# TensorE signals once a pass in the pair stage of a recurrent, gated mixture of experts, and ScalarE and VectorE take up a pair in another order

### Which function is being tuned?

```python
xn = layernorm(x)
# branch 1: layernorm again, recurrence of 16 states, output projection, gate, residual
u = xn1 @ Ws.T + bs + xn1 @ Wi.T + bi
h[t] = tanh(h[t-1] @ A.T + u[t])                  # over 2048 steps
s = (h @ Wo.T + bo) * sigmoid(xn1 @ Wg.T + bg) + xn
# branch 2: experts of width 128, 4 of 16 for each row, and a shared one
w = 2.5 * top4(sigmoid(xn @ gate_w.T) + gate_b)   # chosen scores, scaled to a sum of 1
y = sum_e w[e] * ((silu(xn @ w1[e].T) * (xn @ w3[e].T)) @ w2[e].T)
g = silu(y + shared_expert(xn))
out = x + s * g
```

### What does the change do?

TensorE had four semaphores for a pair stage's results: after the first products (`pair_gu`), the transposes (`pair_ht`), the second products (`pair_down`), and the output projection (`mix_mm`); and `sh_down` for the shared expert. Now it increments one, `pair_pass`, with the last instruction of each pass (`sh_down` stays for the units behind the pairs). All who waited for one of the five now wait for the end of the pass that holds the work. ScalarE's order in a pass was SiLU of pair n+1, split of pair n, eviction of y of pair n-3; it becomes SiLU of n+1, eviction of n-3, split of n+1. VectorE's order was product of n+1, low half of n, copy of the transposes of n-1; it becomes copy of n-1, product of n+1, low half of n+1. The copy of the scan's flag moves from slot 50 to slot 51 on TensorE and VectorE.

```diff
--- before.py
+++ after.py
@@ -351,8 +351,8 @@
                                                     sem("experts_mm"))
         sh_up_g, sh_up_u, gate_mm, u_t = sem("sh_up_g"), sem("sh_up_u"), sem("gate_mm"), sem("u_t")
         state_b_mm, gate_b_mm = sem("state_b_mm"), sem("gate_b_mm")
-        scan_mm, flag_mm, mix_mm, sh_down = sem("scan_mm"), sem("flag_mm"), sem("mix_mm"), sem("sh_down")
-        pair_gu, pair_ht, pair_down = sem("pair_gu"), sem("pair_ht"), sem("pair_down")
+        scan_mm, flag_mm, sh_down = sem("scan_mm"), sem("flag_mm"), sem("sh_down")
+        pair_pass = sem("pair_pass")
 
 
         fb_sum, fb_state, fb_next, fb_copied, fb_end_act, fb_end_dve = (
@@ -372,7 +372,7 @@
         SCAN0 = [6, 24]
         SHIFT = {21: 0, 48: 1}
         OUT_SLOT = 43
-        CHECK, FALLBACK, PARTS = 50, 54, 55
+        CHECK, FLAG, FALLBACK, PARTS = 50, 51, 54, 55
         UNIT_PAIR = tuple(40 + 10 * c // 3 for c in range(10))
         STATES_SLOT = 86
         RANK_SLOT = {6: 4, 21: 5, 36: 6}
@@ -386,6 +386,9 @@
         def mix_place(slot, offset):
             return MIX_SLOT.get(slot - offset)
 
+        def mix_pass(c):
+            return next(slot for slot, unit in MIX_SLOT.items() if unit == c) // SLOTS
+
         def scan_place(slot):
             for p in range(2):
                 at_ = slot - SCAN0[p]
@@ -414,6 +417,10 @@
             first, width = xb_at(n) * PW // 2, PW // 2
             stages = range(first // WH, (first + width - 1) // WH + 1)
             return [max(w for w in range(E + 1) if w % STAGES == i) for i in stages]
+
+        def passed_after(n):
+
+            return n + 2
 
         def y_landed(n):
             return 16 * (n // YS_RING + 1)
@@ -471,7 +478,7 @@
                 if n < XB_RING:
                     eng.wait_ge(w_lo, max(under(n)) + 1)
                 if n >= XB_RING:
-                    eng.wait_ge(pair_gu, n - XB_RING + 1)
+                    eng.wait_ge(pair_pass, passed_after(n - XB_RING - 1))
                 if n in PHASE_PAIR:
                     for batch in PHASE_BATCHES[PHASE_PAIR.index(n)]:
                         eng.wait_ge(x_slotted[batch], 16 * TOPK * BT)
@@ -856,14 +863,14 @@
                             gu[:, j * 2 * F:(j + 1) * 2 * F], x_blk[:, xb_at(n), px, k, j * P:(j + 1) * P],
                             weights_of(b, pw * WH + k * 2 * F, pw * WH + (k + 1) * 2 * F),
                             start=i == 0, stop=i == len(steps) - 1)
-                mm.then_inc(pair_gu, 1)
+                return mm
 
             def pair_h(n):
                 eng.wait_ge(pair_lo, n + 1)
                 for q in range(4):
                     t = eng.transpose(HT[n % UP_BANKS][:, q * P:(q + 1) * P], h_parts[:, n % INNER_RING, q // 2, q % 2, :],
                                       ident_h[:, :])
-                t.then_inc(pair_ht, 1)
+                return t
 
             def pair_y_down(n):
                 yp, hT = YP[n % 2], hT_at[n % INNER_RING]
@@ -878,7 +885,7 @@
                             yp[:, j * D:(j + 1) * D], hT[:, j, ph, :],
                             weights_of(PAIRS[n] + j, pw * WH + WG, pw * WH + WG + W2),
                             start=i == 0, stop=i == 2)
-                mm.then_inc(pair_down, 1)
+                return mm
 
             def u_transpose():
                 eng.wait_ge(u_scaled, 2)
@@ -934,9 +941,8 @@
                     eng.wait_ge(mix_gated, c)
                 for j in range(FT):
                     n = c * FT + j
-                    mm = eng.matmul(SP[0][:, j * D:(j + 1) * D], H_rows[0:HK, n * P:(n + 1) * P], outw_rows[0:HK, :],
-                                    start=True, stop=True)
-                mm.then_inc(mix_mm, 1)
+                    eng.matmul(SP[0][:, j * D:(j + 1) * D], H_rows[0:HK, n * P:(n + 1) * P], outw_rows[0:HK, :],
+                               start=True, stop=True)
 
             def shared_down(c):
                 if c == 0:
@@ -952,7 +958,8 @@
                     for i, (ph, pw) in enumerate(SPLIT3):
                         mm = eng.matmul(SP[1][:, j * D:(j + 1) * D], sh_hT[:, ph, n * P:(n + 1) * P],
                                         w_shared[:, pw * WH + WG:pw * WH + WG + W2], start=i == 0, stop=i == 2)
-                mm.then_inc(sh_down, 1)
+                if c >= len(UNIT_PAIR):
+                    mm.then_inc(sh_down, 1)
 
             def beside(slot):
                 if slot == 1:
@@ -966,7 +973,7 @@
                     scan_step(*place)
                 if slot in SHIFT:
                     scan_shift(SHIFT[slot])
-                if slot == CHECK:
+                if slot == FLAG:
                     scan_check()
                 if slot == FALLBACK:
                     general_recurrence()
@@ -976,17 +983,18 @@
                     shared_down(c)
 
             gates(NB - 1, 1)
-            pair_up(0)
+            pair_up(0).then_inc(pair_pass, 1)
             for n in range(PASSES_OF_PAIRS):
                 beside(SLOTS * n)
                 if n + 1 < NPAIR:
-                    pair_up(n + 1)
+                    last = pair_up(n + 1)
                 beside(SLOTS * n + 1)
                 if 0 <= n - H_BEHIND < NPAIR:
-                    pair_h(n - H_BEHIND)
+                    last = pair_h(n - H_BEHIND)
                 beside(SLOTS * n + 2)
                 if n >= DOWN_BEHIND:
-                    pair_y_down(n - DOWN_BEHIND)
+                    last = pair_y_down(n - DOWN_BEHIND)
+                last.then_inc(pair_pass, 1)
             for c in range(len(UNIT_PAIR), NU):
                 shared_down(c)
 
@@ -1497,6 +1505,8 @@
                 eng.tensor_tensor(differ[:, :], start[0][:, :], start[1][:, :], ALU.not_equal).then_inc(flag_step, 1)
                 eng.wait_ge(flag_step, 1)
                 eng.tensor_reduce(differ_max[:, :], differ[:, :], AX.X, ALU.add).then_inc(flag_step, 1)
+
+            def scan_flag():
                 eng.wait_ge(flag_mm, 1)
                 eng.tensor_copy(flag[:, :], SCAN[0:1, 1:2]).then_inc(flag_step, 1)
 
@@ -1530,9 +1540,7 @@
                                   h_parts[:, n % INNER_RING, 0:nb, 0, :], ALU.subtract).then_inc(pair_lo, 1)
 
             def pair_h(n):
-                eng.wait_ge(pair_ht, n + 1)
-                if n >= INNER_RING:
-                    eng.wait_ge(pair_down, n - INNER_RING + 1)
+                eng.wait_ge(pair_pass, passed_after(n + H_BEHIND))
                 eng.tensor_copy(hT_at[n % INNER_RING].rearrange("p b i f -> p (b i f)"),
                                 HT[n % UP_BANKS]).then_inc(pair_hT, 1)
 
@@ -1544,7 +1552,7 @@
 
             def out_gate(c):
                 tiles = mix_sb[:, c * FT:(c + 1) * FT, :].rearrange("p n d -> p (n d)")
-                eng.wait_ge(mix_mm, c + 1)
+                eng.wait_ge(pair_pass, passed_after(mix_pass(c)))
                 if c == 0:
                     eng.wait_ge(gate_done, 2 * NB)
                 eng.scalar_tensor_tensor(out=tiles, in0=tiles, scalar=1.0, in1=SP[0][:, :], op0=ALU.add,
@@ -1557,6 +1565,12 @@
                 eng.wait_ge(q_low_done, c + 1)
                 eng.scalar_tensor_tensor(out=tiles, in0=tiles, scalar=0.5 * DESCALE, in1=x_m[:, c % XM_RING, :, :],
                                          op0=ALU.mult, op1=ALU.add).then_inc(mix_done, 1)
+
+            def shared_products(c):
+                if c < len(UNIT_PAIR):
+                    eng.wait_ge(pair_pass, passed_after(UNIT_PAIR[c]))
+                else:
+                    eng.wait_ge(sh_down, c - len(UNIT_PAIR) + 1)
 
             def combine(c, k):
                 r = c % FIN_RING
@@ -1567,7 +1581,7 @@
                 for j in range(FT):
                     n, acc = c * FT + j, fin_sum[:, r, j, :]
                     if k == 0:
-                        eng.wait_ge(sh_down, c + 1)
+                        shared_products(c)
                     else:
                         eng.wait_ge(combined, FT * (TOPK * c + k - 1) + j + 1)
                     eng.scalar_tensor_tensor(out=acc, in0=fin_y[:, r, j, k, :], scalar=topk_w[:, n, k:k + 1],
@@ -1581,7 +1595,7 @@
                 r, n, acc = LAST % FIN_RING, LAST * FT + j, fin_sum[:, LAST % FIN_RING, j, :]
                 if j == 0 and k == 0:
                     eng.wait_ge(y_last, 16 * TOPK)
-                    eng.wait_ge(sh_down, LAST + 1)
+                    shared_products(LAST)
                 if j:
                     eng.wait_ge(y_in[r][k], 16 * (FT * (LAST // FIN_RING) + 1))
                 if k:
@@ -1652,6 +1666,8 @@
                     scan_shift(SHIFT[slot])
                 if slot == CHECK:
                     scan_check()
+                if slot == FLAG:
+                    scan_flag()
                 if slot == FALLBACK:
                     general_recurrence()
                 if slot == PARTS:
@@ -1671,19 +1687,19 @@
                     add_x(c)
 
             pair_up(0)
+            pair_split(0)
             for n in range(PASSES_OF_PAIRS):
```

(20 more changed lines are left out.)

### What did one profiled run look like?

How to read it: one execution, slowest core, us unless ns; L and a number is a source line. 1 busy time by engine, 2 the same in 40 slices (tenths; PEclk the granted TensorE clock), 3 DMA queues, 4 the chain that set the end, 5 groups by cost and what they waited for, 6 DMA issues and landing times.

```text
span 463.9 us, 8558 instructions
## 1 busy us (share of the span) xinstructions
PE 290.7 (63%) x2531; PEld 220.5 (48%) x2531; DVE 310.2 (67%) x977; ACT 184.7 (40%) x390; POOL 266.7 (57%) x278
## 2 busy tenths in 40 slices
PE   0346398587778788680696985657967669841110
PEld 0243275355566666560595864444745547620000
DVE  4979979777858567680144765556989559785445
ACT  1771288754635255250254642123444224520000
POOL 2004167777777777777200177764557707777773
PEclk9999589987989899896699997776989789995555
DMA  6999299936699899762999999999999999995553
GB/s 225 334 313 356 81 294 359 319 114 201 169 230 243 226 254 250 209 195 103 217 254 230 259 220 229 174 227 283 305 300 252 205 308 266 309 317 155 156 167 108
DMA packets 145117, 109.19 MB, mean 235 GB/s; under 512 B 84529, under 2 KB 134450, under 8 KB 145074
## 3 DMA queue, kind: packets, MB, share of 16 engines
q1 hardware_dynamic: 131104, 74.48, 64.0%
q0 software_dynamic: 12288, 33.57, 24.6%
q10 hardware_dynamic: 1682, 0.59, 0.5%
HBM read 37.03 MB, written 52.69 MB: 193 GB/s over the span
## 4 chain that ended last, share of the span: by engine, by line
PE 26%; DMA 19%; DVE 9%; POOL 8%; issue 8%; SPq 2%; ACT 2%; ACTq 1%; POOLq 0%; DVEq 0%
PE bank L855 14%; DMA w_stage<-x_slots 13%; POOL xn_parts L646 7%; PE bank L877 6%; DMA x_ring<-in_x 4%; PE bank L864 2%; POOL x_slots L627 2%; SPq L482 2%; DMA x_ring<-h_states 1%; DVE xn_parts L1573 1%; PE bank L953 1%; DVE xn_f L1529 1%; DVE xn_f L1523 1%; ACT xn_f L1850 1%; PE bank L903 1%
## 5 line engine op out<-in xcount | busy, mean ns | idle before, releaser
L646 POOL DMA_INDIRECT xn_parts<-y_slots,slot_u x128 | 129.8, 1014 | 104.8 <-issue 75.3
L627 POOL DMA_INDIRECT x_slots<-xn_parts,slot_u x128 | 130.4, 1019 | 85.2 <-DVE slot_u L1252 35.6
L855 PE MATMUL bank<-w_all,w_stage 128*128 (+1 forms) x864 | 119.3, 293 | 41.1 <-DMA w_stage<-x_slots 30.4
L855 PEld LDWEIGHTS bank<-w_all,w_stage 128*128 128x128 f16 x864 | 87.1, 105 | 64.0 <-issue 32.3
L1523 DVE SCALAR_TENSOR_TENSOR xn_f<-bank,xn_f 128x256 f32<-128x256 f32 x72 | 30.4, 423 | 57.5 <-ACT xn_f L1850 56.7
L1850 ACT ACTIVATE xn_f<-bank 128x256 f32<-128x256 f32 x72 | 27.2, 378 | 67.2 <-PE bank L855 66.4
L1864 ACT ACTIVATE y_ring<-bank 128x512 f32<-128x512 f32 x72 | 42.8, 594 | 21.2 <-PE bank L877 20.7
L1573 DVE SCALAR_TENSOR_TENSOR xn_parts<-xn_parts,topk_w 128x256 f32<-128x256 f32 x90 | 38.8, 480 | 13.0 <-DMA xn_parts<-y_slots,slot_u 13.0
L864 PE MATMUL bank<-ident_h,xn_f 128*128 128x128 f16 x288 | 30.6, 233 | 20.0 <-DVE xn_f L1529 19.8
L768 PE MATMUL bank<-gate_p,mix_sb 128*128 128x256 f16 x168 | 25.5, 313 | 16.4 <-DVE expert_of L1275 6.3
L864 PEld LDWEIGHTS bank<-ident_h,xn_f 128*128 128x128 f16 x288 | 23.2, 109 | 25.7 <-DVE xn_f L1529 23.5
(11 more groups left out here) (215 smaller groups left out, 487.4 us busy)
## 6 DMA issues: line engine op xcount, KB each, us to landing
y_slots<-y_ring SPq DMA_DIRECT2D x72, 256.0 KB, 5.2
x_slots<-zero_h SPq DMA_DIRECT2D x10, 1024.0 KB, 8.5
x_ring<-in_x SPq DMA_DIRECT2D x32, 256.0 KB, 5.8
w_stage<-in_w13t SPq DMA_DIRECT2D x17, 256.0 KB, 3.2
x_ring<-in_x SPq DMA_DIRECT2D x8, 512.0 KB, 7.1
out<-mix_sb SPq DMA_DIRECT2D x15, 256.0 KB
w_stage<-in_w2t SPq DMA_DIRECT2D x17, 128.0 KB, 3.7
x_slots<-zero_h SPq DMA_DIRECT2D x1, 2048.0 KB, 14.2
```

The source lines that it names most:

```text
L627: eng.indirect_dma_start(out=x_slots, out_offset=bass.IndirectOffsetOnAxis(ap=slot_u[:, n * TOPK + k:n * TOPK + k + 1], axis=0), in_=xn_pa ...
L646: eng.indirect_dma_start(out=fin_y[:, r, j, k, :], out_offset=None, in_=y_slots[0:2 * READY_PAIR[c] * P, :], in_offset=bass.IndirectOffset ...
L855: mm = eng.matmul(gu[:, j * 2 * F:(j + 1) * 2 * F], x_blk[:, xb_at(n), px, k, j * P:(j + 1) * P], weights_of(b, pw * WH + k * 2 * F, pw * ...
```

### What were the times without the change?

| what | before |
|---|---|
| time, median of 3 (lowest to highest) | 471.08 us (467.53 to 479.97) |
| the profiled execution's own time; its span | 465.73 us; 463.9 us |
| busy PE / DVE / ACT / POOL | 290.7 / 310.2 / 184.7 / 266.7 us |
| SiLU of a pair (L1850), eviction of y (L1864), mean | 378 ns, 594 ns |
| low half of h (L1529), mean | 417 ns |
| chain that ended last: PE, DMA, DVE, POOL | 26%, 19%, 9%, 8% |
| transposing loads in that chain (w_stage<-x_slots) | 13% |
| the pair stage: first matmul of pair 0; last TensorE work but for the tail | 126.71 us; about 405 us |
| POOL gathers issued back to back behind it | 409.40 to 451 us |

### What did the forecast say?

Scatters set pair 24's start at 224 us, then the pairs' pace sets the end, with about 55 us of gathers behind. First stage 0 us, second stage a gain: 471 - 4 = 467 us, range 456 to 478 us.

### Faster or slower?

Slower: a run takes 3.5% more time than it did.

| | before | changed |
|---|---|---|
| median (lowest to highest) | 468.49 us (462.62 to 479.97, 10 runs) | 483.51 us (479.56 to 494.4, 10 runs) |
| profiled execution; its span | 465.73 us; 463.9 us | 480.82 us; 479.0 us |
| busy PE / DVE / ACT / POOL | 290.7 / 310.2 / 184.7 / 266.7 us | 307.7 / 320.9 / 184.8 / 266.7 us |
| granted clock, mean | 0.846 | 0.807 |
| first matmul of pair 0; of pair 24; of pair 71 | 126.71; 224.06; 401.27 us | 124.14; 235.04; 417.57 us |

The ratio is 1.0354, 95% interval 1.0293 to 1.0416: slower by 3.5%.

A forecast was written before the change was run, and what follows sets the result against it.

The forecast's parts named there:

- The slack: First stage, before pair 24: TensorE stops 16.67 us for loads behind the last scatter, so losses up to that are free.
- all of it fits the slack: First stage: 12 us of added waits, less 4 to 8 us already there, cost 0 us on the end.
- the tanh behind a late SiLU: 13 scan passes: second step's tanh follows a SiLU waiting for the pass's end; 0.9 us a pass, 12 us in all.
- The scatters: First stage: GpSimd issues scatters without a gap, one per 1.25 us, and they set pair 24's start at 224 us.
- The gain in the second stage: 225 to 408 us: earlier split mostly removes TensorE's 19.6 us of low-half waits; 3 to 6 us counted.
- The rival: Bunched ScalarE and VectorE work delays y stores and loads 0.4 us, 16 us over 40 passes: 484 us; slower by over 2%: 0.14.

### Why was the prediction wrong?

The prediction was 467 us within 456 to 478 us; measured were 483.51 us beside 468.49 us, a ratio of 1.0354 (1.0293 to 1.0416).

**The main cause.** In the first 24 passes of the pair stage the change takes away the overlap of TensorE with VectorE and ScalarE. These passes have 16.7 us of slack before pair 24, whose loads wait for the last scatter; TensorE came out of them 27 us later (at 234.4 us instead of 207.4 us), which filled the slack and pushed pair 24 from 224.06 to 235.04 us. With the first 24 passes as before and all later ones as changed, the kernel ran at 0.9978 of the time of before (0.9914 to 1.0042). With only the first 24 changed it ran at 1.0211 (1.0091 to 1.033), and pair 24 started at 234.48 us.

**The slack was read rightly, its user was sized wrongly.** The prediction said that the first stage ends with 16.7 us in which TensorE has nothing to do, that a loss there is free up to that size, and put the loss at 4 to 8 us. The failed step is this size, and with it "all of it fits the slack": the loss was 27 us. Of that, 12.7 us are more idle time of TensorE and 14.3 us are longer busy time of nearly the same matmuls. Three things were left out:

- *The wait in mid-pass.* The prediction counted the tanh behind a late SiLU, 0.9 us a pass, at the start of a pass. That wait is there, ten times at 0.62 us. But each scan pass has a second step, and its sum stands on VectorE behind the side work (routing of later tiles, 1.9 us in the pass that was read). Before, VectorE made product and low half while TensorE was at the second products, began this work 0.1 us behind the pass's end, and the second matmul waited 1.12 us. Now the copy of the transposes is in front and waits for the end of the pass, and the low half waits for ScalarE's high half, which stands behind the eviction of y. So the side work begins 1.7 us after the pass has ended, and the second matmul of the scan waits 1.80 us. 15 waits for a tanh made 13.5 us (6.2 us at the start of a pass, 7.3 us in its middle), where 4 made 4.0 us before; the waits for routing results rose from 3.0 to 6.2 us as well, and that for the scan's flag from 3.9 to 4.6 us.
- *The orders of the work.* The prediction took the new orders as free, or as a gain. With the new orders and each kind of result signalling by itself, TensorE left the first stage at 224.8 us; with VectorE's order of before and ScalarE's still new, at 206.4 us. With one signal a pass and the orders of before it was 227.7 us. Either half alone takes 17 to 20 us, about what the slack holds, and pair 24 starts 2.7 us (orders) or 4.3 us (signals) later; together they take 27 us, and it starts 11.0 us later.
- *The clock.* The prediction priced waits alone. TensorE with gaps in each pass was granted a clock of 0.80 over the stage instead of 0.94, and 582 matmul instructions were busy for 79.27 us, where 584 had taken 65.01 us. So 14.3 us, about half of the loss, is work that ran slower. The busy time of this stage was 71 to 79 us in all five kernels that came out of it late and 62 to 66 us in the three that didn't, so the slower work goes with the waits; that a higher clock would have been granted without the waits is inferred. Nine sets of 12 first products took 2.73 to 2.75 us, where 1.48 us is the time at full clock (before, one took 2.73 us and two 2.43 and 2.60 us). The Trainium skill, "TensorE: Matmul & The Clock Gate", Part 1, says that the array's clock knows two levels, 1.2 and 2.4 GHz; the ratio of 2.75 to 1.48 us, 1.86, is near such a halving.

**The scatters were taken as fixed.** The prediction said that GpSimd issues without a gap and that the scatters set the start of pair 24, so it let nothing in the first stage move the last scatter. GpSimd's scatters are paced by the pairs, and with the pairs this late they waited 13.7 us in 7 waits: the last scatter was issued at 228.26 us instead of 218.32 us. TensorE arrived at 234.4 us and waited only 0.66 us more, so here both came late together; a kernel without that pacing wasn't tried.

**The gain in the second stage.** The prediction expected that most of the 19.6 us for which TensorE waits for low halves go, and 3 to 6 us of that reach the end. The first is right: 1.0 us is left. The second is not borne out: with only the later passes changed the ratio is 0.9978 (0.9914 to 1.0042), no gain that can be measured, and 4 us at most. TensorE now stops one stop further on, at the output projection, which needs VectorE's gate product of the unit before (15.7 us in 11 waits), and VectorE itself stood 14.8 us in 6 waits at the second read of x. With the new orders and each result signalling by itself the same move was there (2.2 us for low halves, 13.8 us for the gate product); with one signal a pass and the orders of before it wasn't (16.1 us for low halves). So the new orders moved a wait along the program and did not take it away. That the late read of x is what holds the gate product, and that the full DMA queues allow only a part of the gain (TensorE waited 17.1 us for block loads after), was argued, and no run separates it.

**The rival.** The way to slower that the prediction named, y stores and loads 0.4 us later in each of 40 passes, was not the main cause: with all of these passes changed and the first 24 as before, the times showed no loss. Its 484 us met the measured 483.51 us by luck, and they aren't its own sum either: 16 us on 467 or 471 us are 483 or 487 us. The way to slower that the kernel did take, the first stage outgrowing its slack, was one that the prediction had ruled out.

**What stays open.** Of the 15.1 us between the two profiled executions, 11.0 us are the later start of pair 24, and 5.3 us come between pair 24 and pair 71 (182.5 instead of 177.2 us). Only the first 24 passes changed gave 2.1%, only the others changed gave nothing in the times, and both gave 3.5%. The traces say otherwise of the second stage: from pair 24 to pair 71 it took 177.2 us before, 177.7 us with only the first 24 passes changed and 178.6 us with ScalarE's order alone, but 182.5 to 187.5 us in all five kernels with one signal a pass or VectorE's new order in the later passes, 185.1 us in the one whose ten times showed no loss. That may be the 1.4% between 2.1% and 3.5%, or scatter of the runs; the two intervals, 1.0091 to 1.033 and 1.0293 to 1.0416, overlap a little. It may also be why the total rose by 2.2% with the signals alone, where pair 24 was only 4.3 us late. One trace of each kernel can't settle it. ScalarE's order alone gave 1.0137 (1.0001 to 1.0273) with a first stage like before's, and that too has no shown cause. Giving the first products their own signal brought pair 24 6.1 us forward, to 228.99 us, while the ratio stayed at 1.0196.

### What carries over to other kernels?

A signal at the end of a pass, in place of one at each result, is free only where nobody works in that pass on what it makes early; list, for each engine, what it did while the producer went on, side work included, for that work moves behind the pass too. When a loss is to vanish in a slack, size the loss with all its waits and the lower clock that may come with them, and compare it with the slack as a range: here an estimate of 4 to 8 us met 16.7 us, and the loss was 27 us. When a wait goes away, look for the next wait in the same engine's program before counting a gain.

### What did the runs show of the hardware?

With gaps of 0.5 to 1.8 us in most scan passes the granted clock was 0.79 between 150 and 175 us and 0.68 between 175 and 207 us, where before it was 0.93 and 0.95; the busy time of nearly the same matmuls over the stage was 22% longer (79.27 to 65.01 us). Gaps alone don't fix the clock. With one signal a pass and the orders of before, 14 waits of about 1 us in the stage, it was 0.82 and then 0.93; and between 150 and 175 us the passes as before had 0.93 in one execution and 1.00 in another.
